# Attention scores by quads of heads: two stacked single-pass products in place of a float32 product and a mask product

## The diff under test

Scores are made by quads of 4 heads (64 rows of queries, 256 columns). The rotated queries are split into a high and a low part, side by side, and transposed together, so that the high part lies over the low one in 128 rows (`stack_a`). A second stack (`stack_b`) has the high part in its upper 64 rows and the mask in the lower 64; both parts come in by DMA, the upper from `stack_a`, the lower from the mask. The keys are likewise split: `keys_a` holds the high keys in both halves, `keys_b` the low keys over an identity. A half tile's scores are four fp32r products of 256 columns. The high part is copied by ScalarE (`query_high`), the low part is a subtraction on GpSimd (`query_low`). The output projection takes float32 operands in two products instead of six fp32r ones, and the splits of its operands go. The query/key/value products of the second sequence, the query transposes (`QT_AT`) and some weight splits stand in other places of the order.

The diff, cut to its core:

```diff
@@ -131,37 +132,40 @@
...
         ks = sb("ks", [P, NB, KVH, HD])
-        krep = sb("krep", [P, NB, KVH, H // KVH, HD])
-        imp = krep[:, :, :, :, :].rearrange("p b k r d -> p (b k r d)")
-        kblk = sb("kblk", [P, NB, DC, HH, KS])
+        khs = hid_hi[:, NB + 1, :].rearrange("p (b n) -> p b n", b=NB)
+        key_mem = hid_lo[:, :, :].rearrange("p s t -> p (s t)")
+        KEYW = NB * QUADS * QH * KS
+        keys_a = key_mem[:, 0:KEYW].rearrange("p (b q h k) -> p b q h k", b=NB, q=QUADS, h=QH)
+        keys_b = key_mem[:, KEYW:2 * KEYW].rearrange("p (b q h k) -> p b q h k", b=NB, q=QUADS, h=QH)
         vblk = sb("vblk", [P, NB, KVH, 2, HD + 1])
-        maskT = sb("maskT", [P, NB, L], BF16)
-
-        QR_BUFS = 4
+        maskT = sb("maskT", [P, NB, L], F32R)
+
+        QR_BUFS, ST_BUFS = 3, 3
         qraw = sb("qraw", [P, G, D])
...
         qs = sb("qs", [P, 2, D])
-        qr = sb("qr", [P, QR_BUFS, D])
-        qT = sb("qT", [P, DC, NB * L])
+        qr = sb("qr", [P, 2, D])
+        qhl = sb("qhl", [P, QR_BUFS, QUADS, 2, QROWS], F32R)
+        stack_a = sb("stack_a", [P, ST_BUFS, QUADS, P], F32R)
+        stack_b = sb("stack_b", [P, ST_BUFS, QUADS, P], F32R)
         nmax = sb("nmax", [P, 3, HH])
...
         o = sb("o", [P, 2, D])
-        oT = sb("oT", [P, 2, DC, P], F32R)
-        oT_lo = hid_hi[:, SLOTS - 3, :].rearrange("p (n c t) -> p n c t", n=2, c=DC)
-        wo_hi = hid_hi[:, SLOTS - 2, :].rearrange("p (c d) -> p c d", c=DC)
-        wo_lo = hid_hi[:, SLOTS - 1, :].rearrange("p (c d) -> p c d", c=DC)
+        oT = sb("oT", [P, 2, DC, P])
 
...
         y1 = sb("y1", [P, Y1_BUFS, D])
+        krep = y1[:, 0:2, :].rearrange("p n (k r d) -> p (n k) r d", k=KVH // 2, r=2 * QH)
+        imp = qraw[:, 0:2, :].rearrange("p n d -> p (n d)")
         st1 = sb("st1", [P, G, 6])
...
         idle = sb("idle", [P, 4])
-        warm = maskT[:, 0, :]
+        warm = ahead[:, 0, :]
         epsc = sb("epsc", [P, 1])
@@ -227,7 +232,7 @@
...
         PT_LAG, PV_LAG = 2, 3
-        QT_AT, NORM_LAG, OT_LAG, WO_LAG, LN_LAG = -3, 4, 5, 6, 6
+        QT_AT, HI_AT, NORM_LAG, OT_LAG, WO_LAG, LN_LAG = -2, -3, 4, 5, 6, 6
         GU_AT = NHT + 1
@@ -327,6 +332,16 @@
...
             for g in range(G):
+                b, t = divmod(g, NT)
+                j = g % ST_BUFS
+                if g >= ST_BUFS:
+                    sp.wait_ge(s_scores, 2 * (g - ST_BUFS) + 2)
+                sp.wait_ge(s_qT, g + 1)
+                sp.dma_start(stack_b[0:QROWS, j, :, :].bitcast(F32), stack_a[0:QROWS, j, :, :].bitcast(F32)).then_inc(l_stack[j], 16)
+                sp.wait_ge(s_maskT, b + 1)
+                sp.dma_start(stack_b[QROWS:P, j, :, :].bitcast(F32),
+                             maskT[QROWS:P, b, t * P:(t + 1) * P].bitcast(F32).unsqueeze(1).to_broadcast([KS, QUADS, P])).then_inc(l_stack[j], 16)
+            for g in range(G):
                 if g < G - 2:
@@ -343,14 +358,19 @@
...
                            allow_small_or_imprecise_dtypes=True).then_inc(s_row, 1)
+            key_id = keys_b[KS:P, :, :, :, :].rearrange("p b q h k -> p (b q h) k")
+            pool.wait_ge(s_row, 1)
+            nc.gpsimd.memset(key_id.bitcast(F32), 1.0).then_inc(s_keyid, 1)
+            pool.wait_ge(s_keyid, 1)
+            nc.gpsimd.affine_select(out=key_id, in_=key_id.bitcast(F32), pattern=[[0, NB * H], [-1, KS]], compare_op=ALU.is_equal, fill=0.0,
+                                    base=0, channel_multiplier=1).then_inc(s_keyid, 1)
 
...
                     pool.wait_ge(s_qr, g - 1)
-                if g >= QR_BUFS:
-                    pool.wait_ge(s_qTp, g - QR_BUFS + 1)
+                    pool.wait_ge(s_qlo, g - 1)
                 q4 = qraw[:, g, :].rearrange("p (h d) -> p h d", d=HD)
@@ -361,7 +381,13 @@
...
                 pool.wait_ge(s_qs, 2 * g + 2)
-                pool.tensor_tensor(qr[:, g % QR_BUFS, :], qc[:, g % 2, :], qs[:, g % 2, :], ALU.add).then_inc(s_qr, 1)
+                pool.tensor_tensor(qr[:, g % 2, :], qc[:, g % 2, :], qs[:, g % 2, :], ALU.add).then_inc(s_qr, 1)
+
+            def query_low(g):
+
+                pool.wait_ge(s_qhi, g + 1)
+                pool.tensor_tensor(qhl[:, g % QR_BUFS, :, 1, :], qr[:, g % 2, :].rearrange("p (q d) -> p q d", d=QROWS),
+                                   qhl[:, g % QR_BUFS, :, 0, :].bitcast(F32), ALU.subtract).then_inc(s_qlo, 1)
 
@@ -391,6 +417,7 @@
...
                 if n == 0:
+                    pool.wait_ge(s_scores, NHT)
                     pool.wait_ge(s_lo_sum, SUMS)
@@ -410,26 +437,31 @@
...
 
+            pool.wait_ge(s_keyid, 2)
             pool.wait_ge(s_xhi1, 1)
...
                 rope(g)
-                if g == NT - 1:
-                    pool.wait_ge(s_wo_hi, 1)
-                    pool.tensor_tensor(wo_lo, wo[:, :, :], wo_hi.bitcast(F32), ALU.subtract).then_inc(s_wo_lo, 1)
+                if g == NT + 1:
+                    gu_low(2)
+                    query_low(NT)
+                    gu_low(3)
+                if g == NT + 3:
+                    norm1(0)
+                if g == 2:
                     gu_low(0)
+                if g == 3:
                     gu_low(1)
...
                         pick(c)
-                    gu_low(2)
-                if g == NT + 1:
-                    gu_low(3)
-                if g == NT + 2:
-                    norm1(0)
+                elif g < G - 1:
+                    query_low(g)
             for g in range(1, G):
+                if g == 2:
+                    query_low(G - 1)
                 if g == G - 1:
@@ -459,18 +491,33 @@
...
                 if b:
-                    act.wait_ge(s_kT, b)
+                    act.wait_ge(s_qc, 2)
+                    act.wait_ge(s_qs, 4)
                 for half in (slice(0, L // 2), slice(L // 2, L)):
...
                 act.wait_ge(s_qkv, g + 1)
+                if g == 0:
+                    act.wait_ge(s_ownp, 1)
                 act.activation(table[:, g, K_AT:K_AT + 2 * KVW], qkv_bank(g)[:, D:QKV], ACT.Copy).then_inc(s_qraw, 1)
...
                 act.wait_ge(s_qTp, g + 1)
-                act.activation(qT[:, :, tok(g)], oT_bank[:, 0:D].rearrange("p (c t) -> p c t", c=DC), ACT.Copy).then_inc(s_qT, 1)
+                if g >= ST_BUFS:
+                    act.wait_ge(s_scores, 2 * (g - ST_BUFS) + 2)
+                act.activation(stack_a[:, g % ST_BUFS, :, :], oT_bank[:, :].rearrange("p (q t) -> p q t", q=QUADS), ACT.Copy).then_inc(s_qT, 1)
+
+            def query_high(g):
+                act.wait_ge(s_qr, g + 1)
+                if g >= QR_BUFS:
+                    act.wait_ge(s_qTp, g - QR_BUFS + 1)
+                act.activation(qhl[:, g % QR_BUFS, :, 0, :], qr[:, g % 2, :].rearrange("p (q d) -> p q d", d=QROWS), ACT.Copy).then_inc(s_qhi, 1)
+
+            def keys_high(b):
+                act.wait_ge(s_kT, b + 1)
+                act.activation(khs[:, b, :], sel_bank[:, 0:QUADS * KS], ACT.Copy).then_inc(s_khs, 1)
 
@@ -533,18 +583,23 @@
...
                 take_qkv(g)
-            load_tables(ACT.Exp)
+                if g == NT - 2:
+                    query_high(0)
             take_qT(0)
             take_qkv(NT)
+            keys_high(0)
+            query_high(1)
+            load_tables(ACT.Exp)
             take_qkv(NT + 1)
             take_qT(1)
+            take_qkv(NT + 2)
             gate_exp(0)
...
                     take_qT(g)
-                if step and NT + 1 + step < G:
-                    take_qkv(NT + 1 + step)
+                if step == 0:
+                    take_qkv(NT + 3)
                 k = step - PT_LAG
@@ -566,11 +621,13 @@
...
                 if step == KEYS_AT:
+                    keys_high(1)
                     gate_exp(1)
+                g = tile_at(step, HI_AT)
+                if g is not None and g > 1:
+                    query_high(g)
                 if step == 0:
                     take_imp(1)
-                    act.wait_ge(l_wo, 16)
-                    act.activation(wo_hi, wo[:, :, :], ACT.Copy).then_inc(s_wo_hi, 1)
                 if step < GU_PIECES:
@@ -668,11 +725,22 @@
...
 
-                dve.wait_ge(s_kT, b + 1)
-                for c in range(DC):
-                    v.tensor_tensor(kblk[:, b, c, :, :],
-                                    sel_bank[:, c * KS:(c + 1) * KS].unsqueeze(1).to_broadcast([P, HH, KS]),
-                                    blk.unsqueeze(2).to_broadcast([P, HH, KS]), ALU.mult).then_inc(s_kblk, 1)
+                dve.wait_ge(s_khs, b + 1)
+                kT = sel_bank[:, 0:QUADS * KS]
+                low = sel_bank[0:QROWS, QUADS * KS:2 * QUADS * KS]
+
+                def spread(src, rows, q, dst, done):
+                    shape = [rows, 2, QH, KS]
+                    v.tensor_tensor(dst[0:rows, b, q:q + 2, :, :],
+                                    src[:, q * KS:(q + 2) * KS].rearrange("p (q k) -> p q k", q=2).unsqueeze(2).to_broadcast(shape),
```

(113 more changed lines are left out.)

## What the kernel has to compute

```python
imp = (gelu(x @ W1 + b1) @ W2 + b2)[..., 0]
_, idx = top_k(imp, 64)                      # then sorted
kv = take(x, idx) @ Wkv                      # 4 key/value heads of 16
k, v = split(kv);  k = rope(k, idx)
q = rope((x @ Wq) as 16 heads of 16, position)
k, v = repeat(k, 4), repeat(v, 4)
scores = einsum('bhld,bhkd->bhlk', q, k) * 0.25
scores = where(idx > query position, -1e9, scores)
attn = softmax(scores) * sigmoid(imp at idx)
x = layernorm(x + einsum('bhlk,bhkd->bhld', attn, v) @ Wo)
out = layernorm(x + (silu(x @ gate.T * gs) * (x @ up.T * us)) @ down.T * ds)
```

## Baseline

| | before |
|---|---|
| median of three runs | 113.91 us (113.5 to 114.01) |
| the profiled execution's own time | 113.72 us |
| its span in the profile | 112.0 us |
| granted TensorE clock | 0.993 |
| TensorE busy | 103.4 us (92%) |
| VectorE busy | 80.6 us (72%) |
| ScalarE busy | 69.1 us (62%) |
| GpSimd busy | 69.2 us (62%) |
| share of the chain of waits on TensorE | 76% |
| float32 scores product (L961), 32 records | 16.3 us |
| mask product (L959), 16 records | 6.1 us |
| addition that ends a rotation (L364) | 8 of 733 ns |
| query copy out of PSUM (L473) | 0.36 us |

### Its profile

One profiled execution on the slowest core, in us unless ns is written; L12 is line 12 of the kernel. 1 busy time (PEld: TensorE's weight loads), 2 busy tenths in 40 slices (PEclk: granted clock), 3 DMA queues, 4 the chain that ended last, 5 costly groups with the idle time before them and its releaser, 6 DMA issues.

```text
span 112.0 us, 2018 instructions
## 1 busy us (share of the span) xinstructions
PE 103.4 (92%) x613; PEld 81.0 (72%) x613; DVE 80.6 (72%) x197; ACT 69.1 (62%) x146; POOL 69.2 (62%) x108
## 2 busy tenths in 40 slices
PE   5968999999999999999999999999979999999910
PEld 2213598666787787978787779998858797899910
DVE  4086665696898699988979796739634776479882
ACT  5005548269987653878687547675564645786870
POOL 7100889958999997999803123313888443699830
PEclk9999999999999999999999999999999999999997
DMA  2999985000000000000000000000000000000244
GB/s 73 225 342 396 411 302 222 0 0 0 6 3 0 0 6 6 0 0 0 0 0 0 6 0 0 0 6 3 0 0 0 0 6 0 0 3 6 96 138 141
DMA packets 3899, 6.71 MB, mean 60 GB/s; under 512 B 1328, under 2 KB 2736, under 8 KB 3632
## 3 DMA queue, kind: packets, MB, share of 16 engines
q1 hardware_dynamic: 3744, 6.43, 16.7%
q10 hardware_dynamic: 144, 0.14, 0.5%
HBM read 5.52 MB, written 1.05 MB: 59 GB/s over the span
## 4 chain that ended last, share of the span: by engine, by line
PE 76%; POOL 6%; DMA 5%; DVE 4%; issue 3%; ACT 3%; POOLq 0%; DVEq 0%; ACTq 0%
PE bank L961 12%; PE bank L984 11%; PE bank L1039 10%; PE bank L1028 9%; PE bank L898 7%; PE bank L968 6%; DMA xT_mem<-xT_dram 5%; PE bank L909 4%; PE bank L874 4%; PE bank L959 3%; PE bank L1005 3%; PE bank L938 2%; PE bank L884 2%; PE bank L1008 1%; POOL hid_hi L398 1%
## 5 line engine op out<-in xcount | busy, mean ns | idle before, releaser
L961 PE MATMUL bank<-kblk,qT 128*128 128x512 f32 x32 | 16.3, 592 | 0.0
L288 DVE SCALAR_TENSOR_TENSOR sh<-bank,early,pr 128x512 f32<-128x512 f32 (+1 forms) x12 | 9.0, 750 | 9.6 <-ACT pr L488 9.6
L984 PE MATMUL bank<-vblk,prT 128*128 128x34 f32 x128 | 15.7, 268 | 0.0
L984 PEld LDWEIGHTS bank<-vblk,prT 128*128 128x128 f32 x128 | 15.6, 192 | 0.2
L488 ACT ACTIVATE pr<-bank,early 128x512 f32<-128x512 f32 (+1 forms) x12 | 8.2, 685 | 9.7 <-PE bank L1039 9.7
L742 DVE TENSOR_REDUCE nmax<-bank 128x8 f32<-128x512 f32 x16 | 11.0, 685 | 3.1 <-PE bank L961 3.1
L553 ACT ACTIVATE prT<-bank 128x512 f32<-128x512 f32 x16 | 9.5, 594 | 5.6 <-PE bank L968 5.5
L968 PEld LDWEIGHTS bank<-const,pr 128*128 128x128 f32 x64 | 7.8, 141 | 6.9 <-issue 6.6
L398 POOL TENSOR_TENSOR hid_lo<-sh,hid_hi 128x512 fp32r<-128x512 f32 x7 | 9.0, 1297 | 6.1 <-ACT hid_hi L494 6.0
L567 ACT ACTIVATE pr<-sh 128x512 f32<-128x512 f32 x16 | 10.0, 627 | 4.5 <-DVE sh L746 4.5
L1028 PE MATMUL bank<-xT_hi,gu_hi 128*128 128x512 f32 x44 | 12.7, 406 | 0.0
(11 more groups left out here) (129 smaller groups left out, 258.8 us busy)
## 6 DMA issues: line engine op xcount, KB each, us to landing
ffn_mem<-gu_dram SPq DMA_DIRECT2D x1, 1408.0 KB, 8.5
xT_mem<-xT_dram SPq DMA_DIRECT2D x2, 512.0 KB, 5.9
xT_mem<-x_dram SPq DMA_DIRECT2D x1, 1024.0 KB, 4.7
out_dram<-ffn_mem SPq DMA_DIRECT2D x8, 128.0 KB, 1.7
ffn_mem<-dw_dram SPq DMA_DIRECT2D x1, 768.0 KB, 9.8
wqkv<-wqkv_dram SPq DMA_DIRECT2D x1, 384.0 KB, 5.8
wo<-wo_dram SPq DMA_DIRECT2D x1, 256.0 KB, 6.6
early<-early_dram ACTq DMA_DIRECT2D x1, 134.5 KB, 2.2
```

The costliest lines, as they stand in the source:

```text
L288: nc.vector.scalar_tensor_tensor(out=hidf[0:rows, n % 3, :], in0=up, scalar=us[0:rows, i:i + 1], in1=sil[0:rows, n % 2, :], op0=ALU.mult, ...
L961: mm(score_bank(k)[:, :], qT[:, half, tok(g)], kblk[:, b, half, :, :], start=False, stop=True).then_inc(s_scores, 1)
L984: last = mm(pv_bank[:, at:at + 2 * (HD + 1)], prT[:, k % 3, j, :], vblk[:, g // NT, kv, :, :], start=True, stop=True)
```

## Measured

New time over old: 1.255, so slower.

The changed kernel takes 142.91 us in the median (142.44 to 144.79, four runs); the kernel before takes 113.70 us beside it. The ratio is 1.255 (95% interval 1.248 to 1.262): 29.2 us slower. The profiled execution took 144.79 us, with a span of 143.1 us.

A forecast was written before the change was run, and what follows sets the result against it. The prediction took TensorE, never idle in attention, as the bound, and GpSimd's chain to tile 4's low half as stalling it. 113.9 + 5 (stall) - 2.5 (regained) = 116.4 us, range 112.8 to 119.3.

The forecast's parts named there:

- the sign: Whole kernel: slower than before, given a chance of 0.68, against 0.23 for faster and 0.09 for within 0.5%.
- TensorE has some 6 us less to do: Attention on TensorE: shorter scores save 8 us over 16 half tiles; more transposes and the float32 projection return 2.3 us.
- the chain on GpSimd alone sets when the low half comes: GpSimd, from gu_lo's first piece at about 26.5 us: its operations sum to 16.6 us, putting tile 4's low half at 43.1 us.
- one stall of about 5 us before scores(6): TensorE at tile 4's query transposes, now ahead of scores(6): waiting for the low half puts it about 5 us behind before.
- The backlog that I named: GpSimd before tile 4: no pause from 25.6 to 43.1 us, so the low half comes late and TensorE stalls about 5 us.
- from scores(8) on 2.5 us are regained: Scores(8) to scores(15): TensorE could regain 3 us, counted as 2.5 us at most because ScalarE gets added copies.
- The rival that the prediction named: Low halves arrive before TensorE needs them; 3 to 4 us of saving stay, ending near 110.5 us; faster was given 0.23.

## Looking back

### Why the prediction was wrong

The prediction gave 116.4 us with a range of 112.8 to 119.3 us; measured were 142.9 us. It had the sign, but the loss was 29.2 us, over ten times the 2.5 us that it gave.

**The main cause.** The change puts a ring through the program orders of three engines: TensorE's scores of an even step stand behind the transposes of a tile's split queries; these wait for GpSimd's low half; this waits for ScalarE's high copy; and that copy stands in ScalarE's order behind the exponential of the odd step before and, from tile 4 on, behind the copy of the attention output. These wait for TensorE's scores and, the copy, for its last transposes of that step. So each tile TensorE finishes a step, then waits, and the overlap of steps is gone once per tile. With the ring alone put into it, the kernel before, with its float32 scores, its mask product and no DMA copies, took 146.3 us against 113.8 us. With ScalarE's copy made one step earlier and GpSimd's pieces of `gu_lo` behind the low halves of tiles 2 to 4, it took 124.9 us. In the changed kernel the same two moves brought 142.9 us down to 123.9 us.

**Step "TensorE has some 6 us less to do".** Right in kind; the terms were off. At full clock a half tile's scores took 0.48 us instead of 0.86 behind 0.22, a saving of 0.60 and not 0.5. The four query transposes took 0.63 us against 0.22 for two, +0.41 per tile and not +0.22. The float32 projection took 0.94 us against 0.79 for the six products, +0.15 and not +0.07. With these figures the saving comes to some 5 us (an estimate for a full clock: 16 x 0.60 less 8 x 0.56). It stood where TensorE waited.

**Step "the chain on GpSimd alone sets when the low half comes".** This is the step that failed. I added up GpSimd's operations (16.6 us to the low half of tile 4) and took ScalarE's high copy as free, a matter of 0.4 us of busy time. The sum of the operations was right: they lasted 1.69, 0.73 and 2.36 us. But GpSimd spent 25.3 us of the span waiting for those copies. I had asked how long ScalarE's instruction lasts and not what stands in front of it. Tile 4's low half ended at 49.3 us and not at 43.1: the first piece of `gu_lo` started at 28.7 us, 2.2 us later than assumed, behind a wait for ScalarE's high half of those weights, and two waits for high copies (3.28 and 1.03 us) came in between.

**Step "one stall of about 5 us before scores(6)".** I took a missed date for a single delay. A ring is paid at every turn: TensorE waited 2.8, 3.1, 4.8, 2.1 and 2.1 us before the transposes of tiles 2, 3, 5, 6 and 7. Before those of tile 4, where the one stall had been foretold, no wait was recorded. The backlog that I named is a second cause but a hidden one. With gu_lo moved behind the low halves and the copy left where it was, the kernel took 143.0 us, no gain; with the copy moved as well, 7.7 us came off (131.6 to 123.9 us). With the copy moved alone, TensorE did wait 2.81 us before tile 4, behind a piece of `gu_lo`.

**Step "from scores(8) on 2.5 us are regained".** Nothing was regained. The last exponential of attention came 31.1 us later than before.

**What the prediction left out: the clock.** Before, TensorE had no pause in the attention loop and kept its full clock. After, it was granted 0.50 from 40 to 50 us, behind a stretch (31 to 40 us) in which it had been busy for 5.85 of 9 us. At that level, 1.2 GHz of 2.4, its products inside the ring last up to twice as long (four transposes of the probabilities 0.85 us instead of 0.44). The Trainium skill, "TensorE: Matmul & The Clock Gate", section "Part 1: The HAM clock gate (the "warmup" mystery)", states that the clock's share is set by how busy the engine has been recently; this trace agrees, with 0.50 behind that stretch. How much of the 29 us it makes stays open. With matmuls laid into the waits the clock rose from about 0.85 to 0.95 and the time fell by 2.6 us. Those matmuls held four of the query transposes back by 3.9 us in all, so some 6 us is an estimate of the clock's part in that kernel.

**The rival that the prediction named** (low halves in time, 110.5 us) didn't come about in any run. In the kernel with both moves TensorE waited only 1.5 us for low halves, and it still took 123.9 us.

**What stays open.** That kernel is still 9.9 us above the one before. Its chain holds a DMA copy of the second stack (3.07 us, of which TensorE waited 0.20), and TensorE's transposes wait 1.7 us for ScalarE's copy of the attention output, which shares their bank. But the kernel before with the unused halves and both moves has no such DMA and is 10.9 us above too. There TensorE waited 5.0 us, before the query transposes of three tiles, for VectorE's read of the same bank. So the transposes' place one step later, right behind those of the attention output, brings waits of its own that the prediction didn't name. What both kernels share is this place, the sixteen added operations and a clock below full (0.92 to 0.97). How the rest divides among these was only read, not tested: no run moved the transposes alone.

### What to carry to other kernels

When a change gives an engine's input a new producer, write down for that producer what stands ahead of it in its engine's program order, and what that waits for; its duration says next to nothing (0.4 us here, 11 us by its place). If the list leads back to the waiting engine's previous step, it is a ring: it is paid once per turn, and it can hide another delay inside it, so that curing that one alone shows nothing (0 us here, 7.7 us once the ring was opened). And where an engine had no pauses before, read its clock again after: here the waits of 2 to 5 us before the query transposes were followed by half the clock.

### What the runs showed of the hardware

In the changed kernel, waits of 2 to 5 us once per tile went with a granted clock of TensorE that fell to half again and again. The windows of the changed kernel, finer:

```profile
35.00:39.00 4.00, 0.96 (x10) 0.85 (x8) 3.49 (x10) 2.96 (x6) 0.77 (x2) 0.86 0.09 20
39.00:44.00 5.00, 4.99 (x24) 4.99 (x24) 1.92 (x4) 2.56 (x4) 4.86 (x9) 0.50 0.24 54
44.00:50.00 6.00, 6.00 (x27) 5.65 (x27) 2.02 (x6) 2.54 (x5) 4.83 (x7) 0.50 0.00 1
```

The engine was busy for 0.96 of 4 us and was then granted half its clock for the 11 us that followed, in which it had hardly a pause. A TensorE that shows 10.00 of 10 us busy can thus be one at half speed: the busy share has to be read with the clock beside it.

A copy of 128 KB from one buffer in SBUF to another took 2.2 us from issue to landing in the median of eight, the one with the mask 2.4 us.
